# Four more tiles under the provisional shift, a place for the last fold mask, and other GpSimd shares in a graph-attention kernel

## The diff under test

The provisional part of chunk 0 grows from 20 to 24 tiles, so that the folds of its first 24 tiles are done in group 6 and its first shift is made in group 7. The mask of chunk 0's last fold gets a place of its own (place 7) and its load moves ahead of the write of the last rows of x1. The product of the first sum with its factor moves from ahead of chunk 1's shift to its third tile. Chunk 2's minimum in PSUM begins anew at pair 5 and is joined with the earlier one by one more instruction at the end. In chunk 3 GpSimd lifts 12 tiles in place of 16. Several turns, spreads, copies and finishing steps stand at other tiles. The diff, without the counts of semaphores that only follow from the shares:

```diff
--- before.py
+++ after.py
@@ -62,13 +62,18 @@
     CHUNK = 2 * GW
     CHUNKS = N // CHUNK
     PAIRS = TILES // 2
-    EARLY = 20
+    EARLY = 24
     EPS = 1e-5
     SLOPE = 0.2
     TINY = 2.0 ** -120
     SCALE = 2.0 ** 53
     FAR = 3.0e38
-    POOL_TILES = tuple(t for t in range(TILES) if t % 2 == 1)
+    POOL_TILES = {
+        0: (),
+        1: tuple(t for t in range(TILES) if t % 2 == 1),
+        2: tuple(t for t in range(TILES) if t % 2 == 1),
+        3: tuple(t for t in range(TILES) if t % 5 in (2, 4)),
+    }
     JOINED = CHUNKS - 1
 
     mask_dram = nc.dram_tensor("mask_dram", [PAIRS, CHUNKS, P, 2, CHUNK], int8, kind="Internal").ap()
...
@@ -86,20 +91,20 @@
         3: chunk_tasks(0, (2, 3)),
         4: chunk_tasks(0, (4, 5)) + chunk_tasks(1, range(5)),
         5: chunk_tasks(1, (5,)) + chunk_tasks(0, (6, 7)) + chunk_tasks(1, (6, 7)),
-        6: chunk_tasks(0, (8, 9)) + chunk_tasks(1, (8, 9)) + chunk_tasks(2, range(4)),
-        7: chunk_tasks(0, (10, 11)) + chunk_tasks(1, (10, 11)) + chunk_tasks(2, (4,)),
+        6: chunk_tasks(0, (8, 9)) + chunk_tasks(1, (8, 9)) + chunk_tasks(2, (0, 1)) + chunk_tasks(0, (10, 11)),
+        7: chunk_tasks(1, (10, 11)) + chunk_tasks(2, (2, 3, 4)),
     }
     FIRST_TASKS = chunk_tasks(0, range(12, 16))
     NEXT_TASKS = chunk_tasks(1, range(12, 16))
-    LATE_TASKS = {1: chunk_tasks(2, range(5, 16)) + chunk_tasks(3, range(1)), 2: chunk_tasks(3, range(1, 16))}
+    LATE_TASKS = {1: chunk_tasks(2, range(5, 16)) + chunk_tasks(3, (0,)), 2: chunk_tasks(3, range(1, 16))}
     TASKS = [task for g in range(2, GROUPS) for task in BACK_TASKS[g]]         + FIRST_TASKS + NEXT_TASKS + LATE_TASKS[1] + LATE_TASKS[2]
     FOLD_STEPS = {
         2: (10, 14, 18, 22),
         3: (10, 14, 18, 22),
         4: tuple(range(4, 32, 2)),
         5: tuple(range(8, 28, 2)),
-        6: tuple(range(0, 32, 2)),
-        7: (4, 5, 6, 7, 8, 11, 14, 15, 19, 23),
+        6: tuple(range(0, 24, 2)) + (27, 28, 29, 30),
+        7: (6, 7, 8, 11, 14, 15, 16, 19, 22, 23),
     }
     IN_BACK = sum(len(BACK_TASKS[g]) for g in range(2, GROUPS))
     IN_FIRST, IN_NEXT = IN_BACK + len(FIRST_TASKS), IN_BACK + len(FIRST_TASKS + NEXT_TASKS)
...
@@ -108,6 +113,8 @@
 
         if n < IN_BACK - len(BACK_TASKS[GROUPS - 1]):
             return n % 5
+        if n == IN_FIRST - 1:
+            return 7
         if n < IN_FIRST:
             return (0, 1, 4)[n % 3]
         if n < IN_NEXT:
...
@@ -161,7 +173,7 @@
 
         base_rows = sb("base_rows", [P, 2, 2, GW])
         with ExitStack() as spare:
-            turned_pens = spare.enter_context(nc.sbuf_tensor("turned_pens", [P, 3, 2, CHUNK], int8))
+            turned_pens = spare.enter_context(nc.sbuf_tensor("turned_pens", [P, 4, 2, CHUNK], int8))
 
         turned = sb("turned", [P, 4, GW])
 
...
@@ -200,7 +212,7 @@
         spectrumT = slope_src
         pens = sb("pens", [P, 2, 2, CHUNK], int8)
         pen_places = [pens[:, i, :, :] for i in range(2)] + [turned_pens[:, i, :, :] for i in range(3)] \
-            + [nearest_pens[:, i, :, :] for i in range(2)]
+            + [nearest_pens[:, i, :, :] for i in range(2)] + [turned_pens[:, 3, :, :]]
         x_rows = sb("x_rows", [P, G, C])
         sumT = sb("sumT", [P, GW])
         x1_rows = sb("x1_rows", [P, 2, G, C])
...
@@ -364,6 +376,8 @@
                     sp.wait_ge(setup_done, 1)
                 elif pen_place(n) in (5, 6):
                     sp.wait_ge(nearest_turned, 2)
+                elif pen_place(n) == 7:
+                    sp.wait_ge(masks_pool, TILES // 2 * GROUPS)
                 if n == IN_NEXT:
                     sp.wait_ge(factor_used, 1)
                 sp.dma_start(pen_places[pen_place(n)], mask_dram[j, c, :, :, :]).then_inc(pens_in[pen_place(n)], 16)
...
@@ -383,18 +397,21 @@
                 4: (0, 2, 2, 3),
                 5: (0, 2, 2, 1),
                 6: (2, 1, 1, 2),
-                7: (2, 2, 1, 0),
+                7: (2, 2, 1, 1),
             }
             n = 0
             for g in range(GROUPS):
                 for s in range(SLOTS):
                     sp.wait_ge(adjT_psum, g * TILES + (s + 1) * KP)
+                    if (g, s) == (GROUPS - 1, SLOTS - 1):
+                        write_mask(g, s)
                     for _ in range(PENS_LOADED.get(g, (0,) * SLOTS)[s]):
                         load_pens(n)
                         n += 1
                     if g + 1 < GROUPS:
                         load_piece(g + 1, s)
-                    write_mask(g, s)
+                    if (g, s) < (GROUPS - 1, SLOTS - 1):
+                        write_mask(g, s)
                     if s == 1 and g > 0:
                         sp.wait_ge(x1_ready, g)
                         sp.dma_start(rows_of_group(x1_dram, g - 1), x1_rows[:, (g - 1) % 2, :, :])\
...
@@ -522,15 +538,15 @@
                 for j in range(len(EARLY_ADDS) if c == 0 else 0, PAIRS):
                     if c > 0:
                         for t in range(0 if j == 0 else 2 * j + 2, min(2 * j + 4, TILES)):
-                            if t in POOL_TILES:
+                            if t in POOL_TILES[c]:
                                 lift(c, t)
                     add_mask(c, j)
                     if c == 0 and j == 6:
                         invert(GROUPS - 1)
-                    if c > 0 and j in (9, 12):
+                    if 0 < c < JOINED and j in (9, 12):
                         invert(GROUPS + 2 * (c - 1) + (0, 1)[j == 12])
-            invert(2 * GROUPS - 2)
-            invert(2 * GROUPS - 1)
+            for i in range(GROUPS - 4, GROUPS):
+                invert(GROUPS + i)
 
         @block.tensor
         def _(pe):
...
@@ -691,9 +707,9 @@
                         back_product(g - 1, k - LEAD + TILES)
                     if g > 0:
                         project(g - 1, k)
-                    if g == GROUPS - 2 and k == 28:
+                    if g == GROUPS - 1 and k == 1:
                         turn_nearest(0, 0)
-                    if g == GROUPS - 2 and k == 31:
+                    if g == GROUPS - 1 and k == 3:
                         spread_least(0)
             for m in range(TILES - LEAD, TILES):
                 back_product(GROUPS - 1, m)
...
@@ -733,28 +749,28 @@
                             turn_rows(GROUPS - 1)
                         if t == 4:
                             project_src(GROUPS - 1)
-                        if t == 6:
+                        if t == 5:
                             project_values(GROUPS - 1)
-                        if t == 11:
+                        if t == 12:
                             pe.wait_ge(values_ready, GROUPS)
                             pe.wait_ge(dst_ready, GROUPS)
                             turn_nearest(0, 1)
                         if t == 13:
                             spread_least(1)
-                        if t == 24:
+                        if t == 27:
                             pe.wait_ge(shift_made, 2)
                             turn_nearest(1, 2)
-                        if t == 25:
+                        if t == 28:
                             spread_least(2)
                     else:
                         if t == 5:
                             turn_attended(2 * c - 2)
-                        if t == 9:
+                        if t == 12:
                             turn_attended(2 * c - 1)
-                        if t == 18 and c + 1 < CHUNKS:
+                        if t == 16 and c + 1 < CHUNKS:
                             pe.wait_ge(rows_taken, 2 * c)
                             turn_nearest(c + 1, c + 2)
-                        if t == 22 and c + 1 < CHUNKS:
+                        if t == 19 and c + 1 < CHUNKS:
                             spread_least(c + 2)
             turn_attended(GROUPS - 2)
             turn_attended(GROUPS - 1)
...
@@ -925,11 +941,11 @@
                         if t == 9:
                             keep_src(GROUPS - 1)
                             keep_values(GROUPS - 1)
-                        if t == 24:
+                        if t == 25:
                             act.wait_ge(shift_change, 1)
                             nc.scalar.activation(first_shift, first_shift, ACT.Exp, scale=SCALE)\
                                 .then_inc(factor_made, 1)
-                        if t == 26:
+                        if t == 28:
                             act.wait_ge(probs_used, EARLY)
                             act.wait_ge(masks_pool, N // 2 // P * GROUPS)
                             act.wait_ge(nearest_taken, 2 * IN_FIRST)
...
@@ -937,21 +953,24 @@
                                 kept = nc.scalar.activation(first_sum[:, b, :], ps[:, b, :], ACT.Copy)
                             kept.then_inc(first_sum_made, 1)
                     for n in range(1, CHUNKS):
-                        for early in POOL_TILES:
+                        for early in POOL_TILES[n]:
                             if c * TILES + t == bent_after(n, early):
```

(68 more changed lines are left out.)

## The program it belongs to

```
x_spec = einsum('nk,nc->kc', adj, x)
out    = einsum('nk,kc->nc', adj, exp(-evals * max(t[0], 1e-8))[:, None] * x_spec)
x      = layernorm(x + out)

Wh    = x @ W
e     = leaky_relu((Wh @ a[:128])[:, None] + (Wh @ a[128:])[None, :], 0.2)
mask  = (adj > 0) | eye(4096)
alpha = softmax(where(mask, e, -9e15), axis=1)
x     = layernorm(x + alpha @ Wh)
```

## Where the time went without the edit

| | before |
|---|---|
| median of 3 runs | 838.89 us |
| profiled execution | 837.9 us, span 836.2 us |
| PE busy | 764.6 us (91%) |
| DVE busy | 645.7 us (77%) |
| ACT busy | 608.0 us (73%) |
| POOL busy | 408.6 us (49%) |
| DMA | 246.05 MB, mean 294 GB/s |

### Profiler output for the unedited kernel

One profiled execution on the slowest core, in us unless ns is written; L12 is line 12 of the kernel. 1 busy time (PEld: TensorE's weight loads), 2 busy tenths in 40 slices (PEclk: granted clock), 3 DMA queues, 4 the chain that ended last, 5 costly groups with the idle time before them and its releaser, 6 DMA issues.

```text
span 836.2 us, 10984 instructions
## 1 busy us (share of the span) xinstructions
PE 764.6 (91%) x3334; PEld 515.0 (62%) x3334; DVE 645.7 (77%) x859; ACT 608.0 (73%) x904; POOL 408.6 (49%) x425
## 2 busy tenths in 40 slices
PE   5999999999999999999999999987686979789994
PEld 4788888888888887867777755443232434343431
DVE  5999999989665867676977697679899799967602
ACT  5788888877787777776777678745674976597664
POOL 1000000005565656577778689111666686669940
PEclk9999999999999999999999999999897999899997
DMA  8999999996888979899899759946998999898992
GB/s 331 415 416 416 415 418 415 416 410 219 282 296 281 325 263 302 286 328 316 278 337 318 266 145 281 267 123 185 270 270 235 307 283 297 216 265 238 284 286 70
DMA packets 100229, 246.05 MB, mean 294 GB/s; under 512 B 5810, under 2 KB 59220, under 8 KB 83796
## 3 DMA queue, kind: packets, MB, share of 16 engines
q1 hardware_dynamic: 90624, 178.28, 59.3%
q0 software_dynamic: 9216, 67.11, 29.5%
q10 hardware_dynamic: 340, 0.08, 0.0%
HBM read 174.15 MB, written 20.97 MB: 233 GB/s over the span
## 4 chain that ended last, share of the span: by engine, by line
PE 56%; DVE 14%; issue 10%; POOL 9%; DMA 7%; ACT 4%; DVEq 1%; SPq 0%; POOLq 0%; ACTq 0%
PE ps L547 20%; PE ps L589 13%; PE ps L685 11%; PE ps L583 5%; DVE ps L1137 5%; PE ps L716 3%; DMA late_rows<-mask_dram 3%; POOL mask L475 2%; POOL turned L472 2%; DVE nearest L1127 2%; POOL late_rows L506 2%; DVE late_rows L1077 2%; DMA x_dram<-x_rows 1%; DVE ps L1134 1%; POOL work L506 1%
## 5 line engine op out<-in xcount | busy, mean ns | idle before, releaser
L472 POOL TENSOR_SCALAR turned<-adjT_high 128x512 f32<-128x512 f32 x112 | 84.3, 753 | 269.8 <-ACT adjT_high L898 258.6
L978 DVE TENSOR_TENSOR adjT_low<-ps,adjT_high 128x512 fp32r<-128x512 f32 x184 | 124.8, 687 | 73.7 <-ACT adjT_high L898 73.0
L978 DVE TENSOR_TENSOR split_low<-work,split_high 128x1024 fp32r<-128x1024 f32 x128 | 156.2, 1225 | 17.5 <-ACT split_high L784 6.6
L784 ACT ACTIVATE split_high<-work 128x1024 fp32r<-128x1024 f32 x128 | 135.5, 1062 | 34.9 <-PE ps L547 27.5
L685 PEld LDWEIGHTS ps<-ident,work 128*128 128x128 f32 x1024 | 126.6, 140 | 54.6 <-issue 32.7
L685 PE MATMUL ps<-ident,work 128*128 128x128 f32 x1024 | 152.9, 272 | 0.0
L716 PE MATMUL ps<-work,values 128*128 128x512 f32 x256 | 126.8, 648 | 23.5 <-ACT work L874 17.4
L898 ACT ACTIVATE adjT_high<-ps 128x512 fp32r<-128x512 f32 x184 | 108.4, 597 | 49.4 <-PE ps L685 47.8
L716 PE MATMUL ps<-late_rows,values 128*128 128x512 f32 x256 | 116.3, 604 | 12.3 <-ACT late_rows L874 12.0
L475 POOL TENSOR_SCALAR mask<-turned 128x512 int8<-128x512 f32 x128 | 110.4, 863 | 10.6
L547 PE MATMUL ps<-split_high,adjT_high 128*128 128x512 f32 x256 | 100.7, 393 | 10.8 <-DVE split_low L978 10.8
(11 more groups left out here) (116 smaller groups left out, 1256.9 us busy)
## 6 DMA issues: line engine op xcount, KB each, us to landing
work<-in_adj SPq DMA_DIRECT2D x64, 1024.0 KB, 11.6
work<-in_adj SPq DMA_DIRECT2D x32, 2048.0 KB, 9.5
work<-mask_dram POOLq DMA_DIRECT2D x32, 1024.0 KB, 7.4
late_rows<-mask_dram POOLq DMA_DIRECT2D x32, 1024.0 KB, 8.2
mask_dram<-mask SPq DMA_DIRECT2D x64, 256.0 KB, 7.2
pens<-mask_dram SPq DMA_DIRECT2D x27, 256.0 KB, 3.6
turned_pens<-mask_dram SPq DMA_DIRECT2D x27, 256.0 KB, 4.2
nearest_pens<-mask_dram SPq DMA_DIRECT2D x10, 256.0 KB, 5.8
```

The lines of the kernel that those rows point to most:

```text
L472: nc.gpsimd.tensor_scalar(clipped, turned_part(g, k), TINY, 0.0, ALU.min, ALU.max)\
L784: nc.scalar.activation(piece_parts(q)[0], work[:, s, q * PIECE:(q + 1) * PIECE], ACT.Copy)\
L978: return nc.vector.tensor_tensor(low, whole, high.bitcast(fp32), ALU.subtract)
```

## Expected

In the tail from 518 us no engine is full; TensorE waits in turn for VectorE's lifts, the shift chain and DMA mask additions. 7 + 2 + 4 - 1.3, nearly 12 us off 838.9, gives 827 us, 816 to 838 in 8 of 10.

## On the chip

Run time went down by 0.74%.

The changed kernel takes 832.95 us (median of 3 runs, 832.61 to 833.0) against 838.89 us: a ratio of 0.9926, 95% interval 0.9906 to 0.9947, 5.9 us less. Its profiled execution has a span of 831.2 us.

What follows compares the result with a forecast made beforehand.

Steps and rivals of the forecast that it cites:

- The hand-over of chunk 0: Passing from provisional to exact shift in chunk 0: 7 of 7.32 us of TensorE waits (3.47 and 3.85) gained.
- The factor of the first sum: Moving this product into chunk 1 lets VectorE go on to the next shift, 2 us gained.
- The earlier turns: Turning and spreading the minimum two to three tiles earlier returns about 2 us each ahead of chunks 2 and 3.
- One more vector pass: Extra VectorE pass at the end of chunk 2's minimum, priced like its folds at 1.29 us lost.
- GpSimd's shares in chunk 3: Four lifts leaving GpSimd in chunk 3 count as nothing: DMA mask additions, 3.85 us each, hold the pace.
- The way to the other side: TensorE waits for unfinished folds once per chunk, added work fills VectorE; ends at 843 us; slower by over 0.3%: 0.13.

## Looking back

### Why the time was right and most of its terms were not

The forecast of 827 us (816 to 838) named the right direction, and its range held 832.95 us; but the gain was 5.9 us where 12 were forecast, and terms that were wrong on both sides met in it. That the time lies in the range is in part luck.

**Main cause.** The kernel is only 5.9 us faster because two gains, each larger than that, end together in one new wait. Everything in the change except the new minimum of chunk 2 (its running minimum, begun anew in PSUM) makes the kernel 10.5 us faster: with the old minimum put back into the changed kernel it took 828.2 us beside 838.7 for the kernel before. The new minimum alone on the kernel before saves 7.2 us (831.5 beside 838.7), but in the changed kernel it costs 4.7 us (832.95 less 828.21). The two gains don't add, because together they end in a wait of VectorE in chunk 2: 11.47 us for a fold mask that lands 27.0 us after its issue, in place of 9.4 us in the kernel before. The prediction had no term for the way of these masks through DMA.

The wait needs both parts. The new minimum takes a 12 us pause out of VectorE's lifts, so that GpSimd issues the first eight mask additions of chunk 1 by 617 us in place of 629, and DMA is full (share 1.05 from 640 to 660 us; 0.93 with the old minimum). The earlier spread of chunk 2's minimum lets the first mask additions of chunk 2 go out while the mask is still on its way. GpSimd's timeline in the changed kernel (mask issued at 657.3, landed at 684.3 us), then with the new minimum alone on the kernel before (653.6, 671.6):

```profile
665.93 0.87 POOL L522 DMA_DIRECT2D work<-mask_dram  x1
669.27 0.88 POOL L522 DMA_DIRECT2D work<-mask_dram  x1
```

```profile
669.55 0.87 POOL L506 DMA_DIRECT2D work<-mask_dram  x1
```

The DMA queues (packets, MB, share) while the mask was on its way, in the changed kernel (27.0 us), with the new minimum alone (18.0 us), and in the changed kernel with the old minimum (11.7 us):

```profile
q0 software_dynamic: 882, 6.32, 84.9%
q1 hardware_dynamic: 1631, 1.57, 19.1%
```

```profile
q0 software_dynamic: 540, 3.90, 78.7%
q1 hardware_dynamic: 1595, 1.50, 26.1%
```

```profile
q0 software_dynamic: 309, 2.14, 66.6%
q1 hardware_dynamic: 1541, 1.43, 36.4%
```

The hardware queue moved about as much each time; the software queue, which carries GpSimd's additions, moved 6.32, 3.90 and 2.14 MB. VectorE reached the fold at 672.8 us in the changed kernel and waited. With the new minimum alone it was held 5.5 us by the later spread of the kernel before and came at 676.3, after the landing; with the old minimum in the changed kernel it came at 679.5, after a landing at 676.0. Finishing the row groups earlier, so that the mask is issued 4 us sooner, left the wait at 11.8 us: it is the time in DMA, not the queue's order. That chunk 2's early additions make the difference between 18.0 and 27.0 us is read from these rows; no run held them back alone.

**The hand-over of chunk 0 (7 us).** The prediction took TensorE's waits of 3.47 and 3.85 us as gained. They did go, and the fold of chunk 0 is done earlier, but chunk 0 took 86.6 us in place of 84.7, and chunk 1 began at 607.37 in place of 603.89 us. A wait that goes is worth something only if the next chain starts earlier, and the step that failed is that the prediction did not follow it on: the spread of chunk 1's minimum now stands behind tile 28's value product, which waits for its mask addition. Put directly behind its turn, at tile 27, the spread starts at 577.94 in place of 584.35 us, chunk 0 takes 81.8 us, and the kernel 828.0 us (ratio 0.9861 to the kernel before; 0.9926 for the changed kernel). Chunk 0's own first product also came 1.6 us later than before; it did so, at 520.78 us, with the new minimum alone too, where nothing differs from the kernel before up to there, so these 1.6 us need no part of the change. No run has both this spread and the factor's product (below) moved back.

**The factor of the first sum (2 us).** This term has the wrong sign. VectorE idles 7.2 us for the spread in any case, so moving the product out of the way freed nothing, while six mask loads wait for it: they go out at 594.5 in place of 588.2 us, leave DMA idle before and meet the first additions of chunk 1. With the product back ahead of the shift, GpSimd issued chunk 1's first addition at the same time (596.48 and 596.60 us), but chunk 1 began 3.4 us earlier and the kernel took 829.4 us; the interval of its ratio (0.9834 to 0.9910) just touches that of the changed kernel (0.9906 to 0.9947), so the size is less sure than the order of events.

**The earlier turns (4 us).** The mechanism was right: VectorE's wait for the spread minimum fell from 5.52 to 0.96 us ahead of chunk 2 and from 8.22 to 1.40 us ahead of chunk 3. The size seems too small, though no run has the earlier turns alone: in the kernel with all but the new minimum, chunks 1 and 2, which end in these hand-overs, are shorter by 5.9 and 4.1 us. Part of the first is a copy of the chunk's sum that ScalarE now does at the end of chunk 1 and not at chunk 2's third tile; TensorE waited for it. TensorE's first value product of chunk 2, in the kernel before and in the changed one:

```profile
688.34 13.16 PE L716 MATMUL ps<-work,values 128*128 128x512 f32 x24 [5.97 <-ACT turned L913]
```

```profile
679.90 12.26 PE L732 MATMUL ps<-work,values 128*128 128x512 f32 x24 [2.21 <-ACT work L890]
```

**One more vector pass (-1.3 us).** The pass did cost 1.22 us, but the prediction missed what the new minimum removes: a single fold of 12.14 us at 598.72 us in the kernel before, which the change turns into 1.29 us. With the new minimum alone the kernel took 7.2 us less, not 1.3 more.

**GpSimd's shares in chunk 3 (nothing).** Nearly right: with the new shares alone the kernel took 836.4 us, 2.3 less (ratio 0.9962, 0.9939 to 0.9986), and chunk 3 61.3 us beside 62.6. The reason given, that the mask additions by DMA hold the pace whoever lifts, fits: the DMA share is 1.03 to 1.06 from 760 to 812 us in the kernel before and in the changed one. Chunk 3 is shorter in the changed kernel mostly because its additions start further ahead of its products: the first addition of chunk 3 in GpSimd's timeline, before and changed,

```profile
754.54 0.86 POOL L506 DMA_DIRECT2D work<-mask_dram  x1
```

```profile
747.30 0.88 POOL L522 DMA_DIRECT2D work<-mask_dram  x1
```

stands 7.2 us ahead of the first product (761.73) in the one and 13.7 us (761.02) in the other, and from that addition to the turn of the last sum it is 69.8 and 72.1 us: with fewer lifts by GpSimd this stretch did not become shorter.

**The way to the other side.** The prediction named waits of TensorE for folds not yet finished, once per chunk. They came, 3.84 us in chunk 1 and 6.24 in chunk 2, but they are not what took the gain back: with the old minimum put back they were 7.99 and 5.24 us, in a kernel of 828.2 us.

### What to carry to other kernels

When engines are coupled through a full DMA, two changes that each help can meet in one new wait; test each alone and with the other, and ask of every faster stage what it will put in front of the loads that the next stage needs. Follow a removed wait to the start of the next chain: an instruction that stands behind one waiting tile in its engine's order can eat the whole gain. And read the longest single instruction of a stretch before pricing a change from group means: one of 12 us among its like of 1.3 us is a cause and not a mean.

### What the runs showed of the hardware

SBUF and PSUM are two on-chip memories. A fold by VectorE that reads its mask and its running minimum from SBUF and writes PSUM took 12.14 us while GpSimd was lifting tiles (12.34 us with the old minimum put back into the changed kernel); the next fold, with the minimum in PSUM, took 1.29 us. In chunk 0, where GpSimd lifts nothing, folds that read both from SBUF (and write SBUF) took about 1.3 us each, four in a row in VectorE's timeline in the kernel before:

```profile
567.63 5.54 DVE L1127 SCALAR_TENSOR_TENSOR nearest<-nearest_pens,minus_dst,nearest 128x1024 f32<-128x1024 int8 x4
```

The long fold ended when GpSimd paused. GpSimd's timeline in the kernel before:

```profile
597.46 2.62 POOL L498 TENSOR_TENSOR work<-base_rows,work 128x1024 f32<-128x1024 f32 x1
...
600.36 2.93 POOL L498 TENSOR_TENSOR work<-base_rows,work 128x1024 f32<-128x1024 f32 x1
...
603.26 3.26 POOL L498 TENSOR_TENSOR work<-base_rows,work 128x1024 f32<-128x1024 f32 x1
...
606.17 3.59 POOL L498 TENSOR_TENSOR work<-base_rows,work 128x1024 f32<-128x1024 f32 x1
613.76 0.88 POOL L506 DMA_DIRECT2D work<-mask_dram  x1 [4.00 <-DVE work L1077]
```

The last lift ends at 609.76 us, and the fold (598.72 + 12.14) at 610.86. The Trainium skill, "SBUF — State Buffer", section "Who interferes with whom", says that a VectorE instruction with two SBUF inputs contends with a GpSimd instruction that reads SBUF, and that the later one to issue is blocked. This trace agrees that the two contend; but the fold stood back behind four lifts in a row, three of which started after it, so here the order of issue alone did not decide. That GpSimd's lifts are what held the fold is read from these rows; no run kept the fold and took the lifts away.

A load of 256 KB on SyncE's queue landed in 9.4 us in the kernel before, in 18.0 us with the new minimum alone and in 27.0 us in the changed kernel. The DMA share of the stretch from 640 to 660 us does not tell them apart by itself (0.94, 1.06 and 1.05); the 3.90 and 6.32 MB that GpSimd's additions moved on their queue while the load was on its way tell the last two apart.
